# Low parts of a row table in eight pieces over four batches, with the row sums a group ahead

**Profile.** How to read it: one execution, slowest core, us unless ns; L and a number is a source line. 1 busy time by engine, 2 the same in 40 slices (tenths; PEclk the granted TensorE clock), 3 DMA queues, 4 the chain that set the end, 5 groups by cost and what they waited for, 6 DMA issues and landing times.

```text
span 3591.8 us, 64047 instructions
## 1 busy us (share of the span) xinstructions
PE 3254.8 (91%) x22280; PEld 2017.6 (56%) x22280; DVE 2206.0 (61%) x3353; ACT 1755.7 (49%) x2123; POOL 2368.0 (66%) x934
## 2 busy tenths in 40 slices
PE   4999959998999899989998999899989998999666
PEld 3888725554555455545554555455545554555455
DVE  6232176667666766676667666766676667666333
ACT  2222236744674477446744674467446744444200
POOL 0000068887787788777877788788777877788421
PEclk9999979999999999999999999999999999999878
DMA  6655621201120112011201120112011202110898
GB/s 226 177 160 153 164 61 32 60 23 51 32 60 23 51 32 60 23 51 32 60 23 51 32 60 23 51 32 60 23 54 29 60 23 54 27 50 22 226 274 222
DMA packets 276312, 263.20 MB, mean 73 GB/s; under 512 B 174480, under 2 KB 175504, under 8 KB 274960
## 3 DMA queue, kind: packets, MB, share of 16 engines
q1 hardware_dynamic: 275984, 258.99, 26.5%
HBM read 157.65 MB, written 101.06 MB: 72 GB/s over the span
## 4 chain that ended last, share of the span: by engine, by line
PE 72%; issue 11%; DVE 9%; POOL 6%; ACT 1%; DMA 1%; DVEq 0%; POOLq 0%; SPq 0%; ACTq 0%
PE ps L668 25%; PE ps L638 11%; PE ps L586 11%; PE ps L604 9%; PE ps L642 6%; PE ps L649 6%; DVE junk L1067 4%; DVE rows L1050 4%; POOL acc_p L901 2%; POOL o_raw L953 1%; PE ps L679 1%; PE ps L640 1%; DVE acc_d L1090 1%; POOL rows_sum L876 1%; POOL acc L909 1%
## 5 line engine op out<-in xcount | busy, mean ns | idle before, releaser
L1067 DVE CUSTOM_DVE_ANT_0 junk<-ps,bias 128x1024 bf16<-128x1024 f32 x1152 | 1410.5, 1225 | 880.6 <-PE ps L604 875.9
L901 POOL TENSOR_TENSOR acc_p<-acc_p,pT 128x1024 f32<-128x1024 f32 x672 | 1693.4, 2520 | 202.4 <-ACT pT L792 143.7
L792 ACT ACTIVATE pT<-ps 128x1024 f32<-128x1024 f32 x1152 | 1117.4, 1022 | 911.8 <-PE ps L649 877.3
L668 PE MATMUL ps<-pT,v_sb 128*64 128x512 f32 x4608 | 1163.5, 627 | 0.0
L649 PE MATMUL ps<-q_rows,rows 63*128 63x256 f32 x4608 | 920.5, 280 | 0.0
L640 PE MATMUL ps<-q_hi,k_st 64*128 64x512 f32 x2304 | 918.4, 399 | 0.0
L638 PE MATMUL ps<-q_hi,k_st 64*128 64x512 f32 x2304 | 915.8, 397 | 0.2
L642 PE MATMUL ps<-q_rows,k_st 64*128 64x512 f32 x2304 | 900.3, 391 | 0.0
L649 PEld LDWEIGHTS ps<-q_rows,rows 63*128 63x128 f32 x4608 | 870.8, 189 | 12.3
L604 PE MATMUL ps<-k_max,q_hi 64*128 64x512 f32 x2304 | 557.6, 466 | 198.5 <-DVE maxes L1067 176.3
L604 PEld LDWEIGHTS ps<-k_max,q_hi 64*128 64x128 f32 x2304 | 297.2, 189 | 651.3 <-DVE maxes L1067 533.2
(11 more groups left out here) (71 smaller groups left out, 2452.9 us busy)
## 6 DMA issues: line engine op xcount, KB each, us to landing
q_scratch<-qk_stage SPq DMA_DIRECT2D x96, 256.0 KB, 3.8
k_scratch<-qk_stage SPq DMA_DIRECT2D x96, 256.0 KB, 3.2
q_hi<-q_scratch SPq DMA_DIRECT2D x192, 128.0 KB, 2.8
k_st<-k_scratch SPq DMA_DIRECT2D x48, 512.0 KB, 3.7
o_scratch<-o_stage SPq DMA_DIRECT2D x96, 256.0 KB, 2.1
o_in<-o_scratch SPq DMA_DIRECT2D x96, 256.0 KB, 12.8
x_sb<-in_xT SPq DMA_DIRECT2D x8, 1536.0 KB, 10.6
v_scratch<-v_stage SPq DMA_DIRECT2D x48, 256.0 KB, 2.6
```

Source lines behind the costliest of these rows:

```text
L668: mm = nc.tensor.matmul(ps_o[half * D:(half + 1) * D, :], v_sb[:, j, :], pT[:, pair_buffer(at, s), half, :], start=(s == 0), stop=(s == NP ...
L792: nc.scalar.activation(pT[:, pair_buffer(gg, s)], ps[:, bank:bank + 2, :], ACT.Exp).then_inc(exp_done, 1)
L901: nc.gpsimd.tensor_tensor(acc_p[:], src, pT[:, pair_buffer(gg, s)], ALU.add).then_inc(pool_added, 1)
L1067: nc.vector.tensor_tensor_reduce(out=junk[:, c, :], in0=banks.rearrange("p a n -> p (a n)"), in1=bias[:, (odd + gl // HG) % 2, cb - c + NC ...
```

**Old kernel.**

| what | us |
|---|---|
| median of 3 runs | 3587.55 (3580.45 to 3603.17) |
| profiled execution | 3593.57, span 3591.8 |
| TensorE busy | 3254.8 (91%) |
| VectorE busy | 2206.0 (61%) |
| ScalarE busy | 1755.7 (49%) |
| GpSimd busy | 2368.0 (66%) |
| maxima on VectorE, L1067 | 1152 of 1.225 |
| adds on GpSimd, L901 (acc_p<-acc_p,pT) | 672 of 2.520 |
| merges on GpSimd, L909 | 96 of 2.487 |
| pieces of low parts on VectorE, L1050 (from rows_sum) | 152 of 1.503 |
| first adds on VectorE, L1090 (acc_d<-pT) | 96 of 1.596 |

**Reference program.**

```python
qkv = _gn(x).reshape(b, s, d) @ w_qkv                  # b=2, s=3072, d=512
attn = jnp.einsum('bhqd,bhkd->bhqk', q, k) * scale
attn = attn + _rel_bias(rel_row_tab, rel_col_tab, h, w)[None]
#   bias[q, k] = rel_row_tab[row(q) - row(k) + 63] + rel_col_tab[col(q) - col(k) + 47]
attn = softmax(attn, axis=-1)
out = jnp.einsum('bhqk,bhkd->bhqd', attn, v)           # then @ w_out, and x is added
```

**Change tried.** The low part of a table is made in 8 pieces of 224 columns (4 of 448 before), two in each of the four batches behind the rounding (two in each of two batches before). VectorE adds the steps 0, 1 and 2 of a group (6, 8 and 10 before), GpSimd the other nine; so VectorE's two adds stand in batches 1 and 2, and the pieces in batches 3, 4, 5 and 0. The row sums move ahead, to the end of batch 5 of the group before the one of the rounding (of group 1 for the fifth table), into two buffers `rows_sum` used in turn. The key sums and their staging move from batches 3 and 4 to 4 and 5.

```diff
-ROW_BUILDS = {(8, 3): (0, 1), (10, 3): (1, 1), (11, 2): (2, 1), (0, 3): (3, 0), (2, 3): (4, 0)}
-LOW_PARTS = 4
+ROWS_SUMMED = {0: (7, 5, 1), 1: (9, 5, 1), 2: (10, 5, 1), 3: (11, 5, 1), 4: (1, 5, 0)}
+ROWS_ROUNDED = {0: (8, 2, 1), 1: (10, 2, 1), 2: (11, 2, 1), 3: (0, 2, 0), 4: (2, 2, 0)}
+LOW_PARTS = 8
+LOW_BATCHES = LOW_PARTS // 2
...
-SUM_BATCH = 3
+SUM_BATCH = 4
...
-DVE_STEPS = (6, 8, 10)
+DVE_STEPS = (0, 1, 2)
...
+def low_parts(gg, k):
+    for n, (rg, rk, ahead) in ROWS_ROUNDED.items():
+        over, at = divmod(gg * NK + k - rg * NK - rk - 1, HG * NK)
+        if at < LOW_BATCHES:
+            yield n, 2 * at, ahead, over < 0
...
-            rows_sum = sb("rows_sum", [128, WR * CB], F32, two)
+            rows_sum = sb("rows_sum", [128, 2, WR * CB], F32, two)
...
+        def sums_of(odd, n, early):
+            if early and n in (1, 2):
+                return p_flat[:, (n - 1) * 2 * 2 * GQ:(n - 1) * 2 * 2 * GQ + n_rows]
+            return rows_sum[:, (ND * odd + n) % 2, :]
...
                 if not early:
-                    pool.wait_ge(rows_ready, LOW_PARTS * n)
+                    pool.wait_ge(rows_ready, LOW_PARTS * (ND * h + n - 1))
...
-                            if i == 1 and 2 * k - 2 in DVE_STEPS[1:]:
-                                add_pair(h, gg, 2 * k - 2)
-                            elif i == 1 and k == 0 and NP - 2 in DVE_STEPS and not (first and gg == 0):
-                                add_pair(h, gg - 1, NP - 2)
...
+                            if i == 1:
+                                for n in steps_before(DVE_STEPS[1:], 2 * k):
+                                    if n >= 2 * k - 2:
+                                        add_pair(h, gg, n)
+                            for n, part, ahead, over in low_parts(gg, k):
+                                if not (ahead and last and not over) and not (first and over):
+                                    ours = ahead and not over
+                                    low_rows(h + 1 if ours else h, 1 - odd if ours else odd, n, part + i)
```

More of the change, by code:

```diff
@@ L77 @@
 ROWS_USED = {0: (8, 0), 1: (10, 0), 2: (11, 4), 3: (0, 0), 4: (0, 0)}
-SUM_BATCH = 3
+SUM_BATCH = 4
 OUT_BANK, SUM_BANK, MAX_BANK = 6, 7, 4
-DVE_STEPS = (6, 8, 10)
+DVE_STEPS = (0, 1, 2)
 POOL_STEPS = tuple(s for s in range(NP) if s not in DVE_STEPS)
 DVE_ADDS, POOL_ADDS = len(DVE_STEPS) - 1, len(POOL_STEPS) - 1
-def batch_after(gg, k, n):
-    return divmod(gg * NK + k + n, NK)
+def low_parts(gg, k):
[3 more added lines that the diff above has]
+            yield n, 2 * at, ahead, over < 0
 def bias_columns(gg, k):
@@ L171, in attention_kernel @@
         p_flat = pT.rearrange("p a h n -> p (a h n)")
-        sums_of = [rows_sum[:], p_flat[:, 0:n_rows], p_flat[:, 2 * 2 * GQ:2 * 2 * GQ + n_rows]]
+        def sums_of(odd, n, early):
+            if early and n in (1, 2):
+                return p_flat[:, (n - 1) * 2 * 2 * GQ:(n - 1) * 2 * 2 * GQ + n_rows]
+            return rows_sum[:, (ND * odd + n) % 2, :]
         with ExitStack() as three:
@@ L769, in _, with round_rows @@
             nc.scalar.activation(q_rows[D:128], acc_d[D:128], ACT.Copy).then_inc(onehots_set, 1)
[L771 to L775, removed]
+            def round_rows(h, odd, n, early=False):
+                act.wait_ge(rows_summed, ND * h + n + 1)
+                nc.scalar.activation(rows[D:128, ROW_ORDER[n], :], sums_of(odd, n, early)[D:128], ACT.Copy
+                                     ).then_inc(rows_rounded, 1)
             def pair_free(h, gg, s):
@@ L812, in _ @@
             for n in range(FIRST_ROWS):
-                round_rows(n, ROW_ORDER[n])
+                round_rows(0, 0, n, early=True)
             act.wait_ge(rows_ready, LOW_PARTS * FIRST_ROWS)
@@ L833, in head @@
                                 bias_column(1 - odd, d, j)
-                        for at, (n, ahead) in ROW_BUILDS.items():
-                            if batch_after(*at, 1) == (gg, k) and not (ahead and last):
+                        for n, (rg, rk, ahead) in ROWS_ROUNDED.items():
+                            if (rg, rk) == (gg, k) and not (ahead and last):
                                 used, more = ROWS_USED[n]
                                 wait(act, pair_filled, NP * (HG * h + used) + more)
-                                round_rows(ND * (h + ahead) + n, ROW_ORDER[n])
+                                round_rows(h + ahead, (odd + ahead) % 2, n)
             over_heads(act, head)
@@ L869, in build_bias, with sum_rows @@
                 ).then_inc(bias_ready, CB)
-            def sum_rows(n, d):
-                early = isinstance(n, int) and n < FIRST_ROWS
+            def sum_rows(h, odd, n, early=False):
                 if not early:
-                    pool.wait_ge(rows_ready, LOW_PARTS * n)
+                    pool.wait_ge(rows_ready, LOW_PARTS * (ND * h + n - 1))
                 nc.gpsimd.tensor_tensor(
-                    (sums_of[n] if early else rows_sum[:])[D:128].rearrange("p (u j) -> p u j", j=CB),
+                    sums_of(odd, n, early)[D:128].rearrange("p (u j) -> p u j", j=CB),
                     rrow_t[D:128].unsqueeze(2).to_broadcast([D, WR, CB]),
-                    rcol_t[D:128, d, :].unsqueeze(1).to_broadcast([D, WR, CB]), ALU.add
+                    rcol_t[D:128, ROW_ORDER[n], :].unsqueeze(1).to_broadcast([D, WR, CB]), ALU.add
                 ).then_inc(rows_summed, 1)
-                pool.wait_ge(rows_summed, n + 1)
+                pool.wait_ge(rows_summed, ND * h + n + 1)
             def subtract_columns(h):
@@ L913, in _ @@
             subtract_columns(0)
-            for n in range(FIRST_ROWS):
-                sum_rows(n, ROW_ORDER[n])
+            for n in range(FIRST_ROWS + 1):
+                sum_rows(0, 0, n, early=True)
             for d in BIAS_ORDER[NCB:]:
@@ L930, in head @@
                             merge(h, gg - 1)
-                        if (gg, k) in ROW_BUILDS:
-                            n, ahead = ROW_BUILDS[gg, k]
-                            if not (ahead and last):
+                        for n, (sg, sk, ahead) in ROWS_SUMMED.items():
+                            if (sg, sk) == (gg, k) and not (ahead and last):
                                 if n == 0:
                                     subtract_columns(h + ahead)
-                                pool.wait_ge(pool_added, POOL_ADDS * (HG * h + gg) + len(steps_before(POOL_STEPS, 2 * k)) - 1)
-                                sum_rows(ND * (h + ahead) + n, ROW_ORDER[n])
+                                pool.wait_ge(pool_added,
+                                             POOL_ADDS * (HG * h + gg) + len(steps_before(POOL_STEPS, 2 * k)) - 1)
+                                sum_rows(h + ahead, (odd + ahead) % 2, n)
             over_heads(pool, head)
@@ L1041, in _, with low_rows @@
             dve.wait_ge(onehots_loaded, 48)
-            def low_rows(n, d, part):
-                dve.wait_ge(rows_rounded, n + 1)
+            def low_rows(h, odd, n, part, early=False):
+                dve.wait_ge(rows_rounded, ND * h + n + 1)
                 width = WR * CB // LOW_PARTS
                 at = slice(part * width, (part + 1) * width)
-                r = rows[D:128, d, at]
-                sums = sums_of[n] if isinstance(n, int) and n < FIRST_ROWS else rows_sum
+                r = rows[D:128, ROW_ORDER[n], at]
                 nc.vector.scalar_tensor_tensor(
-                    out=r, in0=r.bitcast(F32), scalar=neg_lo_t[D:128], in1=sums[D:128, at],
+                    out=r, in0=r.bitcast(F32), scalar=neg_lo_t[D:128], in1=sums_of(odd, n, early)[D:128, at],
                     op0=ALU.mult, op1=ALU.add).then_inc(rows_ready, 1)
@@ L1097, in _ @@
                 max_unit(0, 0, w // NU, w % NU, ps[:, 2 * (w % 3):2 * (w % 3) + 2, :], early=True)
[L1098 to L1101, removed]
+                if w >= NCB and w < NCB + FIRST_ROWS * LOW_PARTS // 4:
+                    for part in range(4):
+                        n, p = divmod(4 * (w - NCB) + part, LOW_PARTS)
+                        low_rows(0, 0, n, p, early=True)
             dve.wait_ge(onehots_set, 1)
@@ L1125, in _ @@
             over_heads(dve, head)
-            if NP - 2 in DVE_STEPS:
-                add_pair(HEADS - 1, HG - 1, NP - 2)
             inverse(1)
```

**After the run.** The edit cost 1.0% of the run time.

The changed kernel took 3630.94 us (median of 4 runs, 3624.05 to 3635.62) against 3590.29 us of the kernel before (4 runs): a ratio of 1.0103, 95% interval 1.0070 to 1.0136. It is about 1% slower, where 3520 us had been forecast.

What follows compares the result with a forecast made beforehand. It took the loop between TensorE and VectorE's maxima as the bound. A gain of 6.1 - 2.8 - 1.5 = 1.8 us a build, times 37 builds, about 67 us less, gave 3520 us, range 3430 to 3610.

Steps and rivals of the forecast that it cites:

- the first add's wait for the merge: VectorE's first add, moved to batch 1, waits for GpSimd's merge, delayed by the row sum: about 1.5 us more a build.
- The term of the builds: Where a row table is built: 6.1 us less 2.8 for waiting pieces and 1.5 for the merge, 1.8 us gained a build.
- half of the eight pieces: Pieces on VectorE beside GpSimd's adds: if half of them wait, a build loses 2.8 us.
- its own prices: Costs a build: 5.5 us if all eight pieces wait for GpSimd, about 1.5 us for the row sum and late merge.
- The rival that the prediction named: At the builds every piece waits and the late merge holds VectorE 2.2 us: 7.7 us a build, near 3647 us; chance 0.18.
- the longest piece of the kernel before: Piece on VectorE, 3.86 us at most: read as the best time plus nearly a whole GpSimd row sum of 3.24 us.

**Why the prediction was wrong.**

The prediction was that a build (the making of one row table, its low part in pieces on VectorE) would lose 1.8 us less than before, 67 us in all, with nothing changed in the groups between the builds. It came to 3520 us; the kernel took 3630.9, 111 more.

- **The step that failed is one left out: what moving VectorE's adds does to the groups without a build.** The sum priced the move only where it freed the builds, and took the first add's wait for the merge as its one cost. It never asked beside what the second of VectorE's two adds would now stand. That is the main cause of the measured outcome: in nearly every group VectorE reaches its second add after GpSimd has begun an add of its own (0.94 us after, in the median), and waits for it; 89 of 96 second adds take over 1.8 us. The add takes 2.53 us in the median and not 1.22. In a group without a build TensorE then stands still once, for 0.83 us in the mean, until VectorE has read the next unit of maxima, and such a group takes 28.3 us and not 27.1. Over 96 groups that is an estimated 96 x 1.2 = 115 us, more than the builds gave.
- **The proof is the order alone.** With the second add issued half a batch earlier, before GpSimd's first, it takes 1.22 us in the median (23 of 96 still wait), a group without a build 27.2 us, and the kernel 3556.3 us, a ratio of 0.9896 (0.9878 to 0.9914): 75 us less than the change, and faster than before. Letting GpSimd wait instead freed the same add, but put the merge off in the groups with a build and took 3658.7 us.
- **The term of the builds came out right, in part by luck.** It expected a build to cost 4.3 us and not 6.1. A head lost 33.7 us to its five builds before and 21.7 after, 6.7 and 4.3 us a build; over 37 builds the 2.4 us are an estimated 89 us gained. It saw rightly that a piece waits for GpSimd's running instruction and that the wait does not shrink with the piece: a piece of 224 columns takes 1.18 us in the median where one of 448 took 1.32, although it needs only 0.447 us by itself. But it let half of the eight pieces wait, and 280 of 304 do (over 0.5 us each). At its own prices (5.5 us if all wait, 1.5 for the merge) that would be an estimated 6.6 us a build, so the prices were too high, and the errors cancelled. Nor did the pieces bring the gain: with VectorE's adds alone moved, builds cost 18.7 us a head, less than with the pieces halved as well.
- **By themselves the adds' moves are worth nothing**: alone in the kernel before, they took 3594.4 us, a ratio of 0.9995 (0.9979 to 1.0011). A head gains 15.0 us at its builds and loses 14.4 in its 12 groups.
- **What makes the change slower and not even is the rest of it.** Four pieces in two batches in place of eight in four took 3605.7 us (ratio 1.0030), since each piece pays its own wait: all pieces of the kernel take 373 us of VectorE in eight and 219 in four. The key sums back in batch 3 took 3616.6 us (ratio 1.0048): with their later staging TensorE waits for the transfer of the last maximum row, 7.8 us in 10 waits between 600 and 3300 us, and with the earlier one it does not. These two, 25 and 14 us by the medians (26 and 20 by the ratios), make up about the 40 us that the change lost, within the intervals; they were not undone together, and the early row sums were not tried alone.
- **The rival that the prediction named was the wrong one.** It gave the slower outcome to the pieces and the late merge at the builds, at 7.7 us a build. Nearly every piece does wait, but a build cost 4.3 us. VectorE does wait for the merge, 41 us in 23 waits between 600 and 3300 us, but in the kernel before with the adds alone moved that wait is 34.5 us, and that kernel is not slower.

The page "SBUF — State Buffer" of the Trainium skill says in "Who interferes with whom" that a VectorE instruction with two inputs in SBUF contends with a GpSimd instruction that reads SBUF, and in "SBUF: two separate sides" that whichever starts first blocks the other for the whole instruction. The trace agrees: the 89 held adds end 1.08 to 1.09 us after the add of GpSimd beside them, nearly the 1.22 us that one takes alone. The longest piece, 3.647 us, began beside an instruction of 3.445 us in which GpSimd makes a bias, before the first group, and ended 0.25 us after it; it is not a row sum that holds it, as the prediction read the longest piece of the kernel before (3.862 us, beside such an instruction of 3.831). The same page of the Trainium skill also says in "Who interferes with whom" that an instruction with at most one SBUF input, outside its two-port modes, does not contend with GpSimd. The trace agrees: the maxima, with one input in PSUM, take 1.22 us in both kernels, 1.23 at most.

**What to carry to other kernels.**

Where an instruction waits for another engine's whole instruction, cutting it up multiplies the waits: four pieces of 1.40 us in the median cost less than eight of 1.18. When work is moved out of a rare crowded place, ask what stands beside it in the ordinary rounds: 1.2 us in each of 96 rounds outweighed 2.4 us in each of 37. A median that doubles with no idle time before the instruction shows such a wait, and half a batch of order may be all that it takes.

**What had not been expected of the hardware.**

The slower kernel has the higher granted clock: 0.975 in the mean against 0.954, and 1.00 (2.4 GHz) in a stretch with a build, where the kernel before had 0.94. Between 600 and 3300 us TensorE's weight loads waited for the maxima 444 times before, up to 3.8 us at a time; after, 653 times and 2.1 us at most. The time did not follow the clock: the kernel before with VectorE's adds alone moved has 0.972 and the time of the kernel before. What the higher clock gave back within the builds was not separated.
